# Interleaving the mask and the head products of the attention scores, quarter by quarter

## The chip, the cores and the metric

One Trainium2 chip, one of its cores. The metric is the device time of one execution in microseconds. The program is written out by hand for each engine; semaphores are the only order between engines.

## The reference, cut to what matters

```
x:   (8, 512, 2048)     ctx: (8, 512, 2048)     windows of W = 128 columns, H = 8 heads of dh = 32
q = Wq.LN(x) + bq ; k = Wk.LN(x) + bk ; v = Wv.ctx + bv          # per window
scores[h,i,j] = q_h[:,i] . k_h[:,j] / sqrt(32)                    # 128 x 128 per head and window
scores = where(mask[j] > 0, scores, -1e9)
attn = softmax(scores, axis=j) ; o = gelu(attn . v)
x = x + tanh(g0) * (Wo.o + bo) * mask
x = x + tanh(g1) * (top-8 router over 64 experts of LN(x), mixed biases)
```

The two products that matter here are the masked scores of 8 heads in 16 windows of 8 batches, and the same scores turned (keys in partitions), from which the exponentials are taken.

## The kernel before, in words

The work goes in 64 units of two windows (256 columns). TensorE, and each other engine, runs down one list of ticks (`SLOTS`, `due`), 16 slots to a unit; the order of a unit's steps on TensorE is fixed by that list. For each unit u TensorE does, among other things, these steps:

- `project` (L281 to L283): q and k, `v_mm` (L296 to L298): v, three products of 4-byte data for each tile.
- `scores(u)` (L301 to L321), called S here: for 4 groups g of 32 partitions (four heads' rows of the array, each group with a PSUM bank of its own of 512 columns). First, four matmuls at L312, one for each group, of 32 rows by 512 columns in bf16: they write the mask term of all four quarters of the bank. Then 16 matmuls at L320, 32 rows by 128 columns in 4-byte data: for each quarter (w, m) the four groups in turn, adding q.k. VectorE takes the row maxima from the banks (`top`, L746).
- `turn_max(u)` (L332): the maxima are turned by one bf16 transpose.
- `scores_turned(u)` (L336 to L358), called T here: 16 matmuls at L350, 32 rows by 128 columns in bf16, for all four quarters of all four groups; then 16 at L357, 32 by 128 in 4-byte data. ScalarE takes the exponentials (`expo`, L621).
- `sums` (L366), `weigh` (L380), `project_out` (L398 to L400), `r_turn` (L413), `r_mm` (L425, L426), and once in 8 units the router: `c_turn`, `w_turn` (L447), `mix` (L462, L463).

The profile holds two records, each with a weight load and a matmul, for each 4-byte matmul of L320, L357, L366 and L380, and one for each bf16 one. So S has 4 + 32 matmul records and T has 16 + 32. PSUM is a ring of seven banks, given out in order by `take`; each bank's next writer waits for its last reader. S and T wait for their four banks ahead of each group's first matmul.

Of the kernel before, what the change touches and what calls it, by code (L numbers as in the profile page):

```python
# [13 lines left out]
NB, D, S = 8, 512, 2048  # L14
# [3 lines left out]
W = 128  # L18
# [9 lines left out]
def bf16_parts(v):  # L28
# [19 lines left out]
    S=0, top=2.75, split=5.75, MT=7.5, mt_ev=9, ST=13.5, exp=16.25, DEN=18.25, PV=20.75, rc=19, on=21,  # L48
# [20 lines left out]
def gated_block_kernel(nc, x, ctx, mask, g_x, g_f, wqT, wkT, wvT, woT, bq, bk, bv, bo, wrT, rb, eb, out):  # L69
    with ExitStack() as st:  # L70
        def sb(name, shape, dt=F32):
            return st.enter_context(nc.sbuf_tensor(name, shape, dt))
# [12 lines left out]
        NC, NV, NRW, NR, NO = 2, 4, 3, 7, 3  # L85
# [17 lines left out]
        q32 = [sb(f"q32_{i}", [128, 2, U]) for i in range(2)]  # L103
        k32 = [sb(f"k32_{i}", [128, 2, U]) for i in range(2)]
# [5 lines left out]
        mxT = [sb(f"mxT{i}", [128, W], BF16) for i in range(2)]  # L110
        sel = [sb(f"sel{i}", [128, 4, W], BF16) for i in range(NRW)]
# [11 lines left out]
        ones3 = sb("ones3", [128, 128], BF16)  # L123
# [93 lines left out]
        bank_of = {}  # L217
# [41 lines left out]
        def bank(kind, n):  # L259
            return ring[bank_of[kind, n][0]]  # L260

        @block.tensor
        def _(e):
            def keep_on(o, n):
                for _ in range(n):
                    e.matmul(o, wqk_hi[:, 0, 0:128], eb2[:, 0:512], True, True)
# [34 lines left out]
            def scores(u):  # L301
                if u == 0:
                    e.wait_ge(v_set, V_ONES3)
                e.wait_ge(q_a, u + 1)
                e.wait_ge(k_v, u + 1)
                e.wait_ge(rows_in[u % NRW], 64 * (u // NRW + 1))
                for g in range(4):
                    _, freed, n = bank_of["S", 4 * u + g]
                    if freed:
                        e.wait_ge(freed, n)  # L310
                    head = slice(32 * g, 32 * g + 32)
                    e.matmul(bank("S", 4 * u + g)[:], ones3[head, :], sel[u % NRW][head, :, :].rearrange("p k i -> p (k i)"),  # L312
                             True, False)
                for w in range(2):
                    cols = slice(w * W, (w + 1) * W)
                    for m in range(2):
                        for g in range(4):
                            head = slice(32 * g, 32 * g + 32)
                            o = bank("S", 4 * u + g)[:, (2 * m + w) * W:(2 * m + w + 1) * W]
                            last = e.matmul(o, q32[u % 2][head, m, cols], k32[u % 2][head, m, cols], False, w == 1 and m == 1)  # L320
                last.then_inc(s_pe, 1)  # L321

            def turn_max(u):
# [11 lines left out]
            def scores_turned(u):  # L335
                if u == TU - 1:  # L336
                    _, freed, n = bank_of["ST", 4 * u]
                    e.wait_ge(freed, n)
                    keep_on(bank("ST", 4 * u)[:], 5)
                e.wait_ge(mt_a, u + 1)  # L340
                for w in range(2):
                    for m in range(2):
                        for g in range(4):
                            if w == 0 and m == 0:
                                _, freed, n = bank_of["ST", 4 * u + g]
                                if freed:
                                    e.wait_ge(freed, n)
                            head = slice(32 * g, 32 * g + 32)
                            o = bank("ST", 4 * u + g)[:, (2 * m + w) * W:(2 * m + w + 1) * W]
                            e.matmul(o, sel[u % NRW][head, 2 * m + w, :], mxT[u % 2][head, :], w == 0 and m == 0, False)  # L350
                for w in range(2):
                    cols = slice(w * W, (w + 1) * W)
                    for m in range(2):
                        for g in range(4):
                            head = slice(32 * g, 32 * g + 32)
                            o = bank("ST", 4 * u + g)[:, (2 * m + w) * W:(2 * m + w + 1) * W]
                            last = e.matmul(o, k32[u % 2][head, m, cols], q32[u % 2][head, m, cols], False, w == 1 and m == 1)  # L357
                last.then_inc(st_pe, 1)  # L358

            def sums(u):  # L360
# [104 lines left out]
            for t in TICKS:  # L465
                if t == SPLIT:
                    e.wait_ge(v_set, V_SUM)
                    e.wait_ge(sm_wr, 16)
                    for k in range(SB):
                        last = e.matmul(PR[:, 0:NX], onef[:], wrst[:, k, :], k == 0, k == SB - 1)  # L470
                    last.then_inc(pe_set, 1)
                for u in due(t, C["S"]):
                    scores(u)
# [9 lines left out]
                for u in due(t, C["ST"]):  # L483
                    scores_turned(u)
# [617 lines left out]
```

## Time and the profile before

| | |
|---|---|
| median of three executions | 1338.8 us (1337.76 to 1339.0) |
| the profiled execution | 1338.8 us |
| its span, first to last instruction | 1336.7 us |
| outside the span | 2.1 us |
| mean granted TensorE clock | 0.996 of full speed |
| matmul records on TensorE | 15371 |

The engines are named PE (matmul on TensorE), PEld (its weight loads, beside the matmuls), DVE (VectorE), ACT (ScalarE), POOL (GpSimd). A record's duration on PE reaches from its start to the end of its results' way through the array, so the records of a stream overlap, and what a matmul takes from the stream is the distance from its start to the next one's start.

### The profile page before, as it was taken

To read this page: it belongs to the slowest core of one execution; us is meant where nothing else is said; L and a number is where in the kernel's file an instruction comes from. 1 tells how busy PE (TensorE), PEld (TensorE's weight loads), DVE (VectorE), ACT (ScalarE), POOL (GpSimd) and SP (SyncE) were. 2 spreads that over 40 slices of the span, in tenths; PEclk is the share of its full clock that TensorE was granted. 3 is DMA by queue.
4 is the path that set the end of the run, shared out by engine and by line. 5 is a ranking of instruction groups with operands and counts; after the bars stand their busy time and mean duration, and the time that the engine had idled before them with its cause. 6 is when DMAs were issued, how large, how long until landed. Compare 5 with 4: busy or idle time off the path is not lost.

```text
span 1336.7 us, 38004 instructions
## 1 busy us (share of the span) xinstructions
PE 1281.4 (96%) x15371; PEld 1135.2 (85%) x15371; DVE 999.8 (75%) x1888; ACT 896.1 (67%) x1592; POOL 715.0 (53%) x663
## 2 busy tenths in 40 slices
PE   2899999999999999999999999999999999999986
PEld 2898898888888899798888889888888889979875
DVE  6567768797678966888678876879767896686666
ACT  2466776766686777766667677676668677776654
POOL 2466655456655665456663665545665566545520
PEclk9999999999999999999999999999999999999999
DMA  8331111631117111451114411163112711141003
GB/s 265 97 105 50 34 38 42 206 109 35 40 57 258 34 39 41 131 184 42 34 41 163 151 35 38 42 207 108 37 39 69 246 34 40 40 130 58 26 5 126
DMA packets 120621, 116.17 MB, mean 87 GB/s; under 512 B 11392, under 2 KB 88320, under 8 KB 120320
## 3 DMA queue, kind: packets, MB, share of 16 engines
q1 hardware_dynamic: 119584, 113.74, 27.6%
q8 instruction: 123, 2.02, 0.6%
q14 instruction: 50, 0.41, 0.1%
q10 hardware_dynamic: 864, 0.01, 0.0%
HBM read 80.06 MB, written 33.65 MB: 85 GB/s over the span
## 4 chain that ended last, share of the span: by engine, by line
PE 89%; ACT 4%; DVE 3%; DMA 1%; issue 1%; POOL 1%; SPq 1%; ACTq 0%; DVEq 0%; POOLq 0%
PE ring L281 10%; PE ring L282 9%; PE ring L283 9%; PE ring L398 5%; PE ring L366 5%; PE ring L400 5%; PE ring L399 5%; PE ring L357 4%; PE ring L297 4%; PE ring L296 4%; PE ring L298 4%; PE ring L320 4%; PE ring L380 4%; PE ring L413 4%; PE PR L425 3%; PE ring L462 2%
## 5 line engine op out<-in xcount | busy, mean ns | idle before, releaser
L281 PE MATMUL ring<-z_hi,wqk_hi 128*128 128x256 f32 x1024 | 298.1, 291 | 27.5 <-DVE z_lo L937 23.7
L1018 POOL TENSOR_TENSOR cx_lo<-cx,cx_hi 128x512 fp32r<-128x512 f32 x128 | 165.4, 1292 | 257.8 <-ACT cx_hi L602 257.8
L282 PE MATMUL ring<-z_hi,wqk_lo 128*128 128x256 f32 x1024 | 291.3, 285 | 0.0
L283 PE MATMUL ring<-z_lo,wqk_hi 128*128 128x256 f32 x1024 | 291.1, 284 | 0.0
L281 PEld LDWEIGHTS ring<-z_hi,wqk_hi 128*128 128x128 f32 x1024 | 197.8, 193 | 39.9 <-issue 39.9
L783 DVE SCALAR_TENSOR_TENSOR xt<-ring,cst,mg 128x256 f32<-128x256 f32 x256 | 112.1, 479 | 143.4 <-PE ring L400 143.4
L767 DVE RECIPROCAL o<-ring 128x512 f32<-128x512 f32 x64 | 214.1, 3346 | 1.1 <-PE ring L366 1.1
L1012 POOL TENSOR_TENSOR z_lo<-z,z_hi 128x1024 fp32r<-128x1024 f32 x63 | 151.6, 2406 | 117.6 <-ACT z_hi L586 117.6
L282 PEld LDWEIGHTS ring<-z_hi,wqk_lo 128*128 128x128 f32 x1024 | 198.2, 194 | 0.0
L283 PEld LDWEIGHTS ring<-z_lo,wqk_hi 128*128 128x128 f32 x1024 | 198.1, 193 | 0.0
L1024 POOL TENSOR_TENSOR X<-X,xt 128x512 f32<-128x512 f32 x128 | 163.5, 1280 | 48.7 <-DVE xt L783 38.5
L641 ACT ACTIVATE hc<-X,ln 128x256 f32<-128x256 f32 x256 | 109.2, 497 | 103.2 <-POOL X L1024 103.2
L594 ACT ACTIVATE q<-ring,cst 128x256 f32<-128x256 f32 x64 | 30.5, 476 | 219.1 <-PE ring L283 219.1
L746 DVE TENSOR_REDUCE mx<-ring 128x4 f32<-128x512 f32 x256 | 158.8, 682 | 20.9 <-PE ring L320 20.9
L1028 POOL TENSOR_TENSOR ot_lo<-o,ot_hi 128x512 fp32r<-128x512 f32 x64 | 82.3, 1286 | 135.8 <-ACT ot_hi L633 135.8
L398 PE MATMUL ring<-ot_hi,wo_hi 128*128 128x256 f32 x512 | 150.8, 294 | 3.3 <-POOL ot_lo L1028 3.3
L296 PE MATMUL ring<-wv_hi,cx_hi 128*128 128x256 f32 x512 | 149.8, 293 | 0.0
L400 PE MATMUL ring<-ot_lo,wo_hi 128*128 128x256 f32 x512 | 145.3, 284 | 0.0
L297 PE MATMUL ring<-wv_lo,cx_hi 128*128 128x256 f32 x512 | 144.6, 282 | 0.0
L298 PE MATMUL ring<-wv_hi,cx_lo 128*128 128x256 f32 x512 | 144.4, 282 | 0.0
L399 PE MATMUL ring<-ot_hi,wo_lo 128*128 128x256 f32 x512 | 144.3, 282 | 0.0
L1005 POOL TENSOR_SCALAR z<-X,ln 128x256 f32<-128x256 f32 x252 | 137.9, 559 | 0.0
(134 smaller groups left out, 3035.0 us busy)
## 6 DMA issues: line engine op xcount, KB each, us to landing
cx<-in_ctx SPq DMA_DIRECT2D x128, 256.0 KB, 2.7
out_y<-X SPq DMA_DIRECT2D x128, 256.0 KB, 3.0
X<-in_x SPq DMA_DIRECT2D x112, 256.0 KB, 5.4
mg<-in_mask SPq DMA_DIRECT2D x64, 128.0 KB, 3.2
X<-in_x SPq DMA_DIRECT2D x8, 512.0 KB, 8.3
sel<-rows_d SPq DMA_DIRECT2D x256, 3.0 KB
X<-in_eb SPq DMA_DIRECT2D x2, 512.0 KB, 8.2
X<-in_wqT SPq DMA_DIRECT2D x1, 512.0 KB, 11.3
```

The source lines that it names most:

```text
L281: e.matmul(o, wqk_hi[:, t, cols], z_hi[:, t, :], t == 0, False)
L282: e.matmul(o, wqk_lo[:, t, cols], z_hi[:, t, :], False, False)
L283: last = e.matmul(o, wqk_hi[:, t, cols], z_lo[:, t, :], False, t == DT - 1)
L296: e.matmul(o, cx_hi[:, k, :], wv_hi[:, k, :], k == 0, False)
L297: e.matmul(o, cx_hi[:, k, :], wv_lo[:, k, :], False, False)
L298: last = e.matmul(o, cx_lo[:, k, :], wv_hi[:, k, :], False, k == DT - 1)
L398: e.matmul(o, wo_hi[:, m, cols], ot_hi[:, m, :], m == 0, False)
L399: e.matmul(o, wo_lo[:, m, cols], ot_hi[:, m, :], False, False)
L400: last = e.matmul(o, wo_hi[:, m, cols], ot_lo[:, m, :], False, m == 1)
L767: e.reciprocal(o32[u % NO][:], bank("DEN", u)[:].rearrange("p (m i) -> p m i", m=2)).then_inc(rc_v, 1)
L1018: e.tensor_tensor(cx_lo[:], cx[p % NC][:], f32(cx_hi[:]), ALU.subtract).then_inc(cxlo_g, 1)
L1024: e.tensor_tensor(xs, xs, xt[j][:], ALU.add).then_inc(x1_g, 1)
```

## The change: what it does

Both S and T go quarter by quarter. In S the four bf16 matmuls of 512 columns become 16 of 128 columns. In S and in T each quarter's four bf16 matmuls (one for each group) now stand directly ahead of that quarter's four 4-byte matmuls. Each quarter has its own start and stop flag, where before the start flag stood once for a bank and the stop flag once. The columns that pass through the array, the operands, the banks, the waits and the signals are the same.

```diff
@@ scores(u)
-                for g in range(4):
-                    _, freed, n = bank_of["S", 4 * u + g]
-                    if freed:
-                        e.wait_ge(freed, n)
-                    head = slice(32 * g, 32 * g + 32)
-                    e.matmul(bank("S", 4 * u + g)[:], ones3[head, :], sel[u % NRW][head, :, :].rearrange("p k i -> p (k i)"),
-                             True, False)
                 for w in range(2):
                     cols = slice(w * W, (w + 1) * W)
                     for m in range(2):
                         for g in range(4):
+                            if w == 0 and m == 0:
+                                _, freed, n = bank_of["S", 4 * u + g]
+                                if freed:
+                                    e.wait_ge(freed, n)
                             head = slice(32 * g, 32 * g + 32)
                             o = bank("S", 4 * u + g)[:, (2 * m + w) * W:(2 * m + w + 1) * W]
-                            last = e.matmul(o, q32[u % 2][head, m, cols], k32[u % 2][head, m, cols], False, w == 1 and m == 1)
+                            e.matmul(o, ones3[head, :], sel[u % NRW][head, 2 * m + w, :], True, False)
+                        for g in range(4):
+                            head = slice(32 * g, 32 * g + 32)
+                            o = bank("S", 4 * u + g)[:, (2 * m + w) * W:(2 * m + w + 1) * W]
+                            last = e.matmul(o, q32[u % 2][head, m, cols], k32[u % 2][head, m, cols], False, True)
                 last.then_inc(s_pe, 1)
@@ scores_turned(u)
                 for w in range(2):
+                    cols = slice(w * W, (w + 1) * W)
                     for m in range(2):
                         for g in range(4):
...
-                            e.matmul(o, sel[u % NRW][head, 2 * m + w, :], mxT[u % 2][head, :], w == 0 and m == 0, False)
-                for w in range(2):
-                    cols = slice(w * W, (w + 1) * W)
-                    for m in range(2):
+                            e.matmul(o, sel[u % NRW][head, 2 * m + w, :], mxT[u % 2][head, :], True, False)
                         for g in range(4):
                             head = slice(32 * g, 32 * g + 32)
                             o = bank("ST", 4 * u + g)[:, (2 * m + w) * W:(2 * m + w + 1) * W]
-                            last = e.matmul(o, k32[u % 2][head, m, cols], q32[u % 2][head, m, cols], False, w == 1 and m == 1)
+                            last = e.matmul(o, k32[u % 2][head, m, cols], q32[u % 2][head, m, cols], False, True)
                 last.then_inc(st_pe, 1)
```

## Rows read from the trace of the kernel before

**Rows 1.** The page: busy time by engine, and the chain by engine.

```profile
PE 1281.4 (96%) x15371; PEld 1135.2 (85%) x15371; DVE 999.8 (75%) x1888; ACT 896.1 (67%) x1592; POOL 715.0 (53%) x663
...
PE 89%; ACT 4%; DVE 3%; DMA 1%; issue 1%; POOL 1%; SPq 1%; ACTq 0%; DVEq 0%; POOLq 0%
```

**Rows 2.** Windows: one ordinary unit, S to S; columns: length, busy per engine, clock.

```profile
675.86:694.19 18.33, 18.33 (x235) 16.50 (x235) 14.08 (x28) 12.60 (x24) 11.90 (x12) 1.00 0.13 38
```

**Rows 3.** Timeline, matmuls around S: start, length from first start to last end.

```profile
693.98 0.28 PE L400 MATMUL ring<-ot_lo,wo_hi 128*128 128x256 f32 x1
694.19 0.39 PE L312 MATMUL ring<-sel,ones 32*128 32x512 bf16 x4
694.41 1.06 PE L320 MATMUL ring<-k,q 32*128 32x128 f32 x32
695.40 0.50 PE L425 MATMUL PR<-ht_hi,wr 128*128 128x512 f32 x1
```

**Rows 4.** Timeline, matmuls around T.

```profile
689.63 0.28 PE L298 MATMUL ring<-wv_hi,cx_lo 128*128 128x256 f32 x1
689.84 0.40 PE L350 MATMUL ring<-mxT,sel 32*128 32x128 bf16 x16
690.08 1.11 PE L357 MATMUL ring<-q,k 32*128 32x128 f32 x32
691.12 0.38 PE L398 MATMUL ring<-ot_hi,wo_hi 128*128 128x256 f32 x1
```

**Rows 5.** Timeline in narrow windows inside T: fourth bf16 wave, then 4-byte waves.

```profile
690.02 0.23 PE L350 MATMUL ring<-mxT,sel 32*128 32x128 bf16 x4
690.08 0.33 PE L357 MATMUL ring<-q,k 32*128 32x128 f32 x4
...
690.08 0.45 PE L357 MATMUL ring<-q,k 32*128 32x128 f32 x8
...
690.08 0.56 PE L357 MATMUL ring<-q,k 32*128 32x128 f32 x12
```

**Rows 6.** One line's instructions, whole span: duration min/median/max in ns.

```profile
L320 PE MATMUL ring<-k,q x2048: 267/270/372, 38.9 to 1275.0; 32*128 32x128 f32 x187
...
L350 PE MATMUL ring<-mxT,sel x1024: 214/214/225, 54.0 to 1284.2; 32*128 32x128 bf16 x171
...
L357 PE MATMUL ring<-q,k x2048: 270/270/323, 54.2 to 1285.1; 32*128 32x128 f32 x187
```

**Rows 7.** Timeline, weight loads inside T, in the same moments.

```profile
690.02 0.42 PEld L357 LDWEIGHTS ring<-q,k 32*128 32x128 f32 x12
```

**Rows 8.** Groups of weight loads by line: busy us, mean ns.

```profile
L357 PEld LDWEIGHTS ring<-q,k 32*128 32x128 f32 x2048 | 62.9, 187 | 0.0
...
L380 PEld LDWEIGHTS ring<-P,v 128*32 128x32 f32 x2048 | 57.9, 110 | 34.5 <-issue 33.8 <-DVE xt L783 0.3
...
L350 PEld LDWEIGHTS ring<-mxT,sel 32*128 32x128 bf16 x1024 | 15.2, 92 | 10.7 <-issue 2.6 <-ACT mxT L614 0.7
```

**Rows 9.** Timeline at 55 us, where S follows T directly: matmuls, then loads.

```profile
54.70 0.62 PE L357 MATMUL ring<-q,k 32*128 32x128 f32 x16
55.15 0.38 PE L312 MATMUL ring<-sel,ones 32*128 32x512 bf16 x3
...
54.72 0.41 PEld L357 LDWEIGHTS ring<-q,k 32*128 32x128 f32 x9
55.04 0.10 PEld L312 LDWEIGHTS ring<-sel,ones 32*128 32x128 bf16 x3
```

**Rows 10.** Timeline: a bf16 matmul outside the 32-row groups.

```profile
687.38 0.23 PE L332 MATMUL ring<-idb,mxb 128*128 128x128 bf16 x1
687.45 0.61 PE L413 MATMUL ring<-ident,hc 128*128 128x128 f32 x4
```

**Rows 11.** Waits of PE: us in total, times, longest.

```profile
PE ring L281 <- DVE z_lo L937: 23.7, 1, 23.7
PE ring L462 <- DVE wt_lo L868: 11.7, 8, 1.6
PE ring L281 <- POOL z_lo L1012: 3.7, 1, 3.7
PE ring L398 <- POOL ot_lo L1028: 3.3, 2, 2.6
```

## The prediction

> **What bounds the kernel now.** I read the page first, for who is busy and who is on the chain that ends last. TensorE is busy 96% of the span and holds 89% of the chain; VectorE, next, has 75% [rows 1]. Shares over a whole span can hide stages with another bound, so I then took one ordinary unit by the windows view, from one S to the next: 18.33 us long, TensorE busy in all of it, VectorE 14.08, ScalarE 12.60, GpSimd 11.90 [rows 2]. The reader is to see that nothing in the unit lets TensorE wait, with over 4 us of free time on the next engine. The view of waits says the same from the other side: TensorE's waits are one of 23.7 us and one of 3.7 us at the start, eight of at most 1.6 us ahead of the router's mix, and two for ot_lo near the end [rows 11]. So a nanosecond more or less in TensorE's stream counts once for each unit, 64 times, and the question is only what S and T cost in that stream. That I read from start to start, in the timeline around each block, since the records' own lengths overlap.
>
> S: first start 694.19, the next step's first start 695.40, so 1.21 us. The four long bf16 matmuls run side by side and hold the stream for 694.41 - 694.19 = 0.22 us (512 columns); the 32 records behind them last 1.06 us from first start to last end [rows 3]. With a record of 0.270 [rows 6], the last starts 0.79 us after the first, so 32 records are 8 waves of four, 0.11 us apart. The last wave to the next step is 694.41 + 0.79 = 695.20 to 695.40, 0.20 us: where the array goes from four 32-row groups to one of 128 rows, it takes 0.09 us more than a wave.
>
> T: 689.84 to 691.12, 1.28 us, though the columns are the same as in S [rows 4]. The 16 bf16 matmuls take 690.08 - 689.84 = 0.24, four waves of 0.06; the 4-byte part takes 690.08 to 691.12, 1.04, where S has 0.99. This 0.05 is what the whole prediction turns on.
>
> **Where T loses 0.05 us.** The narrow windows show it [rows 5]. The fourth bf16 wave starts at 690.02. The first 4-byte wave starts at 690.08, but its four records end 0.33 after their start; the second wave ends at 0.45, the third at 0.56. A later record lasts 0.270 and the longest of T lasts 323 ns [rows 6]; the second wave ends 0.45 - 0.33 = 0.12 after the first and the third 0.11 after the second, so the whole delay, 323 - 270 = 53 ns, sits in the first wave. The loads say why. Those of T's first three 4-byte waves start at 690.02 and are done in 0.42 [rows 7]: with 0.187 for one [rows 8] that is 0.23 from the first wave of loads to the third, some 0.11 a wave. They start with the matmul in front of them, never earlier. Behind a 4-byte wave of 0.11 such a load is just covered. Behind a bf16 wave of 0.056 (690.08 - 690.02, less rounding) it is not: 0.11 - 0.056 = 0.054, the 53 ns. In S the wave in front is the one of 512 columns, 0.22 long, which covers the load with room, so S pays nothing.
>
> The opposite turn, 4-byte to bf16, is cheap in its loads: 92 ns in the records against 187 [rows 8]. The trace of before has it once inside the 32-row groups, at 55 us, where S follows T directly: the bf16 loads start at 55.04, with the last 4-byte wave, and the matmuls at 55.15, one wave of 0.11 later [rows 9]. I take nothing for this turn; its upper bound is the 0.09 us that the change between group layouts takes.
>
> **The change part by part.** Removed: in S the one cover of 0.22 us in front of the loads. Added: twelve more bf16 records in S, no more columns. Moved: the bf16 waves, so that each of the four quarters begins with one. Each quarter is now a bf16 wave of 0.056, then a stall of 0.053 for the load, then two 4-byte waves of 0.11.
>
> In S: four bf16 waves are 4 x 0.056 + 0.010 (T's four take 0.24 instead of 0.224, the first being slower) = 0.234 against 0.227 for the long ones (0.22 from the rounded starts; 512 columns at T's rate of 0.056 a quarter would be 0.224): +0.007. Stalls: four instead of none, 4 x 0.053 = +0.212. Sum +0.219, S goes from 1.21 to 1.43 us.
> In T: the bf16 waves are as many and as long as before. Stalls: four instead of one, 3 x 0.053 = +0.159. T goes from 1.28 to 1.44 us.
> Together 0.378 us a unit.
>
> A rule from the Trainium skill beside this: the page TensorE: Matmul & The Clock Gate, in its section on LDWEIGHTS, has the load take its columns divided by 1.2 GHz, which is 107 ns for 128. By it a stall is 107 - 56 = 51 ns, the unit grows by 7 x 0.051 + 0.007 = 0.364 us and the program by 22.9 us over 63 units; by the rows it is the 23.8 us below. The rows measure 0.11 from load to load, so I stay with them.
>
> Costed at nothing: the waits for the banks, which still stand before the first matmul of each group in the first quarter, in the same order; the start and stop flags, of which no row shows a cost. In T the one wave with start flags is also the first after the change of layout, and 0.010 slower than the others; if it were the flags, six more such waves would give 6 x 0.010 x 64 = 3.8 us, my upper bound for them. The other engines: S ends 0.22 us later behind its start, and VectorE's maxima and ScalarE's exponentials begin that much later, but what TensorE asks of them comes later too, and each has more than 4 us free in a unit [rows 2]. What is late next is nothing; the whole unit is longer. Queues of transfers carry nothing of the change.
>
> The sum: the first S comes before the wait of 3.7 us for z_lo, which takes its growth in, and the last T stands before a wait for ot_lo [rows 11]; that leaves 63 of each. 63 x 0.219 + 63 x 0.159 = 13.8 + 10.0 = 23.8 us. The profiled execution took 1338.8 us, 2.1 more than its span, and that is also the median of the three. 1338.8 + 23.8 = 1362.6 us.
>
> Bounds of the terms: the stall from 0.050 (0.11 less a bf16 wave of 0.06, all rounded) to 0.057 (0.113 a wave, which is 0.79 / 7, less 0.056); seven of them, 63 times, give 22.1 to 25.1 and with the 0.4 of the waves 22.5 to 25.6. With the 3.8 us above, 1361 to 1368.
>
> **The rivals.**
> Loads run ahead (the other side). If the loader can use the time of two 4-byte waves to fetch two loads ahead, the next quarter's load is there in time, and the stall that T has now goes too. Place: the start of each quarter. Price: 0.053 x 64 = 3.4 us less, 1335.4 us. It decides if a load can start before the matmul ahead of it in its group has started. Against it: all loads of T's first waves start with that matmul, not sooner [rows 5, 7], although the bf16 loads before were short and left the loader idle.
> The stall is hidden anyway, because the order of the groups shifts against one another and one group's matmul fills another's gap. Then nothing changes: 1338.8. Against it: the four records of a wave start together and are late together [rows 5].
> The turn from 4-byte to bf16 costs a drain. Then each of the six new turns of a unit (three in S, three in T) takes the 0.09 us of a layout change: 6 x 0.09 x 63 = 34 us on top, 1396.6 us. Against it is the one turn in the trace, at 0.11 [rows 9]; it had 512 columns behind it, and it is only one.
> The short bf16 matmuls lose their side-by-side run, or each added pair of load and matmul asks for a slot of its own. The nearest row is the single bf16 matmul of 128 columns at L332, which holds the stream for 687.45 - 687.38 = 0.07 us [rows 10]. Twelve added in S: 12 x 0.066 = 0.79 us a unit, 50 us, with the stalls then covered: about 1389 us. Against it: T's sixteen go four to a wave in 0.24 us [rows 4].
> That last rival has a rule behind it: the same page of the Trainium skill, in its section on the back-to-back issue gap, gives a sustained 81 ns for a matmul of 128 columns with its load and 131 ns for one of 512. By this, 16 short ones for 4 long ones cost 16 x 81 - 4 x 131 = 772 ns a unit and 49 us in all.
>
> **How the numbers follow.** My forecast, stalls of about 53 ns at each quarter and no more than the bounded extras: 0.78. Drain at each turn: 0.06. A slot for each added pair: 0.04. Something between forecast and these, a part of a drain or a part of the stall: 0.03. Loads ahead: 0.05. Hidden: 0.04. The predicted time is the forecast's, 1362.6 us. Its own bounds, 1361 to 1368, hold most of 0.78; to have 8 in 10 I open them for the in-between cases, a third of the stalls covered at the low end (1338.8 + 16 = 1355) and a fifth of a drain at each turn at the high end (1362.6 + 34 / 5 = 1369.4): 1355 to 1370. A difference under 0.2%, 2.7 us, is about what a measurement of this kernel cannot tell from none. Slower by more: 0.78 + 0.06 + 0.04 + 0.03 = 0.91. Within it: 0.04. Faster by more than 0.2%: 0.05, the rival of the loads, whose 3.4 us is 0.25%.
>
> **What would show each step.** In the profile after, around an ordinary unit: S from its first start to the next step's 1.43 us, T 1.44, the unit 18.33 + 0.38 = 18.71, with TensorE busy in all of it and its waits as before. The 4-byte records of L320 and L357 would have 323 ns in one of two, so their means go to about (270 + 323) / 2 = 297; if they stay near 270, there are no stalls. Bf16 waves would start 0.11 after the second 4-byte wave of the quarter before; 0.20 there would be the drain. If bf16 records start one by one 0.06 apart, it is the slots. I am wrong above all if the turn from 4-byte to bf16, for which I have one row, costs more when it comes three times in a block, or if the stall, which I have from one place in T, is not paid again in each quarter.

## The result and the profile after

The changed kernel takes 1362.2 us (median of six, 1360.31 to 1362.91) against 1338.66 us before in the same comparison: 1.0173 times, 95% interval 1.0163 to 1.0183. It is slower by 23.5 us; 1362.6 us was forecast.

The page of the profile after has 768 more matmul records, 12 for each unit, and 24.4 us more of busy TensorE (1305.8 against 1281.4 in [rows 1]). TensorE's share of the span stays 96%, and the busy time of each other engine stays within 1 us:

```profile
span 1361.6 us, 39540 instructions
PE 1305.8 (96%) x16139; PEld 1160.9 (85%) x16139; DVE 1000.7 (73%) x1888; ACT 896.3 (66%) x1592; POOL 715.5 (53%) x663
```

One ordinary unit of after by the windows view, from S to S, as in [rows 2]:

```profile
689.22:707.91 18.69, 18.69 (x247) 16.87 (x247) 14.08 (x28) 12.60 (x24) 11.92 (x12) 1.00 0.13 37
```

The unit is 18.69 us long where it was 18.33. TensorE is still busy in all of it, and the others have the same work as before, to 0.02 us. So the time is in TensorE's own stream. The timeline around S of after, which answers to [rows 3]:

```profile
689.00 0.28 PE L399 MATMUL ring<-ot_lo,wo_hi 128*128 128x256 f32 x1
689.22 0.23 PE L317 MATMUL ring<-sel,ones 32*128 32x128 bf16 x4
689.28 0.45 PE L321 MATMUL ring<-k,q 32*128 32x128 f32 x8
689.56 0.23 PE L317 MATMUL ring<-sel,ones 32*128 32x128 bf16 x4
689.62 0.45 PE L321 MATMUL ring<-k,q 32*128 32x128 f32 x8
689.89 0.23 PE L317 MATMUL ring<-sel,ones 32*128 32x128 bf16 x4
...
690.28 0.45 PE L321 MATMUL ring<-k,q 32*128 32x128 f32 x8
690.66 0.50 PE L424 MATMUL PR<-ht_hi,wr 128*128 128x512 f32 x1
```

S now takes 690.66 - 689.22 = 1.44 us (1.21 before). A wave is here four matmuls, one for each 32-row group, that run side by side. A quarter takes 689.89 - 689.56 = 0.33 us from its bf16 wave to the next one; the record of its first 4-byte wave starts 0.06 after the bf16 wave. Two 4-byte waves need 0.22 of the 0.33; the other 0.11 is the short bf16 wave (0.056) and the stall (0.053), which the profile counts in the first 4-byte record. The weight loads of the same moments show where the stall sits:

```profile
689.23 0.31 PEld L321 LDWEIGHTS ring<-k,q 32*128 32x128 f32 x8
689.45 0.11 PEld L317 LDWEIGHTS ring<-sel,ones 32*128 32x128 bf16 x4
689.56 0.31 PEld L321 LDWEIGHTS ring<-k,q 32*128 32x128 f32 x8
```

The 4-byte loads start with the bf16 wave (689.23), two waves of them follow one another, and the bf16 loads of the next quarter start 0.22 later (689.45), so each wave of 4-byte loads takes 0.11. The bf16 matmuls follow their loads by 0.11 (689.56), which is the stream of the last 4-byte wave. The stream stands still where a load of 0.11 has only the bf16 wave of 0.06 to run beside.

T of after, answering to [rows 4, 5], has the same shape and the same length, 704.84 - 703.40 = 1.44 us (1.28 before):

```profile
703.40 0.24 PE L352 MATMUL ring<-mxT,sel 32*128 32x128 bf16 x4
703.46 0.45 PE L356 MATMUL ring<-q,k 32*128 32x128 f32 x8
703.74 0.23 PE L352 MATMUL ring<-mxT,sel 32*128 32x128 bf16 x4
...
704.46 0.45 PE L356 MATMUL ring<-q,k 32*128 32x128 f32 x8
704.84 0.39 PE L397 MATMUL ring<-ot_hi,wo_hi 128*128 128x256 f32 x1
```

The groups of matmuls by line give the mean of a 4-byte record, 297 ns in both blocks. With the undelayed half at 270, the other half is 2 x 297 - 270 = 324 on average, a stall of 54.

```profile
L321 PE MATMUL ring<-k,q 32*128 32x128 f32 x2048 | 93.0, 297 | 0.0
L356 PE MATMUL ring<-q,k 32*128 32x128 f32 x2048 | 92.9, 297 | 0.0
```

### The profile page after: what moved, and what is told of

The parts are those of the page before. It is cut to its first block, busy times and chain, and to the rows that moved or that the text cites. A ratio compares the mean times of both kernels' runs of the same rounds, so it can differ in the third digit from the quotient of the medians.

```text
span 1361.6 us, 39540 instructions
## 1 busy us (share of the span) xinstructions
PE 1305.8 (96%) x16139; PEld 1160.9 (85%) x16139; DVE 1000.7 (73%) x1888; ACT 896.3 (66%) x1592; POOL 715.5 (53%) x663
## 4 chain that ended last, share of the span: by engine, by line
PE 89%; ACT 4%; DVE 3%; DMA 1%; issue 1%; SPq 1%; POOL 1%; ACTq 0%; DVEq 0%; POOLq 0%
PE ring L281 10%; PE ring L282 9%; PE ring L283 9%; PE ring L397 5%; PE ring L356 5%; PE ring L321 5%; PE ring L365 5%; PE ring L398 5%; PE ring L399 5%; PE ring L296 4%; PE ring L297 4%; PE ring L298 4%; PE ring L379 4%; PE ring L412 3%; PE PR L424 3%; PE ring L461 2%
## 5 line engine op out<-in xcount | busy, mean ns | idle before, releaser
L281 PE MATMUL ring<-z_hi,wqk_hi 128*128 128x256 f32 x1024 | 298.7, 292 | 28.0 <-DVE z_lo L936 24.5
L281 PEld LDWEIGHTS ring<-z_hi,wqk_hi 128*128 128x128 f32 x1024 | 197.9, 193 | 40.4 <-issue 40.4
L296 PE MATMUL ring<-wv_hi,cx_hi 128*128 128x256 f32 x512 | 150.0, 293 | 0.0
## 6 DMA issues: line engine op xcount, KB each, us to landing
X<-in_wqT SPq DMA_DIRECT2D x1, 512.0 KB, 11.7
```

The costliest lines, as they stand in the source:

```text
L281: e.matmul(o, wqk_hi[:, t, cols], z_hi[:, t, :], t == 0, False)
L296: e.matmul(o, cx_hi[:, k, :], wv_hi[:, k, :], k == 0, False)
```

## The experiments

All but the last change only the order or the cut of the bf16 and 4-byte matmuls of S and T, or the flags on them. "Stall" is the delay of a 4-byte wave behind a bf16 wave. "Load theory" is the prediction's: a 4-byte load starts no earlier than the matmul in front of it in its group, and what that matmul does not cover is a stall.

**One block at a time.** First S in the order of the change with T as before, then T with S as before.

```diff
-                for g in range(4):
...
-                    e.matmul(bank("S", 4 * u + g)[:], ones3[head, :], sel[u % NRW][head, :, :].rearrange("p k i -> p (k i)"),
-                             True, False)
...
+                            e.matmul(o, ones3[head, :], sel[u % NRW][head, 2 * m + w, :], True, False)
```

```diff
-                            e.matmul(o, sel[u % NRW][head, 2 * m + w, :], mxT[u % 2][head, :], w == 0 and m == 0, False)
-                for w in range(2):
-                    cols = slice(w * W, (w + 1) * W)
-                    for m in range(2):
+                            e.matmul(o, sel[u % NRW][head, 2 * m + w, :], mxT[u % 2][head, :], True, False)
```

> S goes quarter by quarter as in the change, T stays as it was. Load theory (a 4-byte weight load of 0.11 us starts with the matmul in front of it, and a bf16 wave of 0.056 us covers only half): S pays four stalls of 53 ns, so S grows from 1.215 to 1.44 us, 0.227 x 63 = 14 us, about 1353 us; T unchanged at 1.279. Pieces theory (each short bf16 matmul costs a slot of its own): nearly the whole change, 1362 us, lies here, since T had sixteen short ones before. If S and T act on one another through the waits of other engines, the parts will not add up to the whole.

> T goes quarter by quarter as in the change, S stays as it was. Load theory: three more stalls of 53 ns, T from 1.279 to 1.44 us, 0.162 x 63 = 10 us, about 1349 us. Pieces theory: no more pieces than before in T, so no change, 1339 us. This run is what tells the two apart.

S alone: 1352.84 us, ratio 1.0107 (1.0093 to 1.0121), +14.8 us against 1338.0. T alone: 1347.19 us, ratio 1.0066 (1.0053 to 1.0080), +9.2 us. Together 24.0, and the change as a whole is 23.5. T has as many pieces as before and pays; the theory of a slot for each piece falls. In T alone the means by line tell the blocks apart:

```profile
L355 PE MATMUL ring<-q,k 32*128 32x128 f32 x2048 | 92.9, 297 | 0.0
L320 PE MATMUL ring<-k,q 32*128 32x128 f32 x2048 | 69.2, 270 | 0.0
```

**S cut in quarters, but not interleaved.**

```diff
-                for g in range(4):
...
-                    e.matmul(bank("S", 4 * u + g)[:], ones3[head, :], sel[u % NRW][head, :, :].rearrange("p k i -> p (k i)"),
-                             True, False)
+                for w in range(2):
+                    for m in range(2):
+                        for g in range(4):
+                            e.matmul(o, ones3[head, :], sel[u % NRW][head, 2 * m + w, :], w == 0 and m == 0, False)
                 for w in range(2):
                     cols = slice(w * W, (w + 1) * W)
...
```

> S alone: sixteen bf16 matmuls of 128 columns in place of four of 512, but all of them ahead of the 4-byte ones, as T has it; nothing interleaved. Load theory: one stall of 53 ns and 7 to 11 ns for the waves, S 1.279 us, 0.064 x 63 = 4.0 us, about 1342.7 us. Pieces theory: 12 x 0.066 = 0.79 us a unit, about 1389 us. A theory in which it is interleaving as such that costs: no change, 1338.8 us.

1341.82 us, ratio 1.0023 (1.0014 to 1.0031), +3.8 us; 4.0 was expected, of one stall a unit and slightly slower bf16 waves. The timeline of S has the shape of T before [rows 4]: 1.28 us from 678.48 to 679.76.

```profile
678.48 0.40 PE L316 MATMUL ring<-sel,ones 32*128 32x128 bf16 x16
678.72 1.11 PE L323 MATMUL ring<-k,q 32*128 32x128 f32 x32
679.76 0.50 PE L428 MATMUL PR<-ht_hi,wr 128*128 128x512 f32 x1
```

It cost without any interleaving, because the last piece ahead of the 4-byte loads got short.

**S interleaved in two halves of 256 columns.**

```diff
+                for m in range(2):
+                    for g in range(4):
+                        e.matmul(bank("S", 4 * u + g)[:, 2 * m * W:(2 * m + 2) * W], ones3[head, :],
+                                 sel[u % NRW][head, 2 * m:2 * m + 2, :].rearrange("p k i -> p (k i)"), True, False)
+                    for w in range(2):
...
+                            last = e.matmul(o, q32[u % 2][head, m, cols], k32[u % 2][head, m, cols], False, w == 1)
```

> S alone, interleaved in two halves: a bf16 wave of 256 columns, then the four 4-byte waves of its two quarters, and the same again. Load theory: a bf16 wave of 256 columns holds the stream for 0.11 us and so covers the load; no stall, S 1.22 to 1.23 us, at most 1 us in all, 1338.8 to 1340 us. Fixed price for each turn from bf16 to 4-byte: one or two of 53 ns, 1342 to 1345.5 us. Price of interleaving two element types (a partial drain at the turn back from 4-byte to bf16): a gap over 0.11 us ahead of the second bf16 wave.

1338.70 us, ratio 1.0004 (0.9995 to 1.0013): no difference. Interleaved, and with a start flag twice in a bank, S takes 677.25 - 676.03 = 1.22 us:

```profile
676.03 0.29 PE L314 MATMUL ring<-sel,ones 32*128 32x256 bf16 x4
676.15 0.62 PE L321 MATMUL ring<-k,q 32*128 32x128 f32 x16
676.59 0.28 PE L314 MATMUL ring<-sel,ones 32*128 32x256 bf16 x4
676.70 0.62 PE L321 MATMUL ring<-k,q 32*128 32x128 f32 x16
677.25 0.50 PE L426 MATMUL PR<-ht_hi,wr 128*128 128x512 f32 x1
```

The bf16 wave holds the stream for 0.12 and 0.11 us (in the second half 676.70 - 676.59), as long as a wave of 4-byte loads takes, and the mean of the records at L321 is 271 ns. This is the run that decides: the same turns between the two types, with a longer wave in front, cost nothing. A fixed price for a turn is out.

**The flags.** The order of the change with start and stop once in a bank, in S (shown) and in T.

```diff
-  e.matmul(o, ones3[head, :], sel[u % NRW][head, 2 * m + w, :], True, False)
+  e.matmul(o, ones3[head, :], sel[u % NRW][head, 2 * m + w, :], w == 0 and m == 0, False)
...
-  last = e.matmul(o, q32[u % 2][head, m, cols], k32[u % 2][head, m, cols], False, True)
+  last = e.matmul(o, q32[u % 2][head, m, cols], k32[u % 2][head, m, cols], False, w == 1 and m == 1)
```

> The changed kernel with the start flag only on the first bf16 matmul of each bank and the stop flag only on the last 4-byte one, as before; the order of the change. Load theory: the flags cost nothing, same time as the changed kernel, 1362 us, means of the 4-byte records 297 ns. Flag theory (a start in each quarter costs some 10 ns or more): 1358 us or less.

1362.62 us, ratio 1.0181 (1.0166 to 1.0196); the changed kernel has 1.0173 (1.0163 to 1.0183). The flags cost nothing that can be measured. The slower first bf16 wave of T, which the prediction had bounded with them, goes with the change of layout: in T of after every quarter has a start flag, and its first bf16 wave lasts 0.24 us, the later ones 0.23.

**Half as many turns.** Two bf16 waves of 128 columns, then the four 4-byte waves of the two quarters, twice in S and twice in T.

```diff
                 for w in range(2):
                     for m in range(2):
...
                             e.matmul(o, ones3[head, :], sel[u % NRW][head, 2 * m + w, :], w == 0 and m == 0, False)
+                    for m in range(2):
                         for g in range(4):
```

> S and T interleaved by pairs of quarters: two bf16 waves of 128 columns, then the four 4-byte waves of these two quarters, twice. Load theory: two stalls a block: S 1.215 + 0.007 + 2 x 0.053 + up to 0.010 = 1.33 to 1.34 us, T 1.279 + 0.053 = 1.33 us; 0.17 x 63 = 10.7 us, less what comes back elsewhere in the unit (the full change kept 0.367 of its 0.389 us), about 1349 us. The mean of the 4-byte records is 270 + 53/4 = 283 ns. Any theory in which the price is for the first turn only, or for the number of bf16 pieces: 1362 us.

1348.63 us, ratio 1.0075 (1.0060 to 1.0090), +10.1 us, and 283 ns for the mean of the records in both blocks. T takes 678.03 - 676.70 = 1.33 us, with two stalls:

```profile
676.70 0.29 PE L353 MATMUL ring<-mxT,sel 32*128 32x128 bf16 x8
676.82 0.67 PE L358 MATMUL ring<-q,k 32*128 32x128 f32 x16
677.32 0.28 PE L353 MATMUL ring<-mxT,sel 32*128 32x128 bf16 x8
677.43 0.67 PE L358 MATMUL ring<-q,k 32*128 32x128 f32 x16
678.03 0.38 PE L399 MATMUL ring<-ot_hi,wo_hi 128*128 128x256 f32 x1
```

Beside the halves above it isolates the cause: the same 0.12 us of bf16 stream stands ahead of the 4-byte matmuls, once as one wave of 256 columns (no stall) and once as two of 128 (a stall). Only the wave directly in front covers the load.

Two more explanations fall with these runs. The price is not for the number of matmuls: this run has as many as the changed kernel and costs 13.6 us less. Nor does the 4-byte wave wait for the bf16 result of its own columns in the bank: here and in the halves these were begun the same 0.12 us before, and in T of before [rows 5] three other waves lie between, with the same stall of 53 ns.

**A still shorter wave in front.** Each bf16 wave of S (shown) and T as two.

```diff
-  e.matmul(o, ones3[head, :], sel[u % NRW][head, 2 * m + w, :], True, False)
+  e.matmul(o[:, 0:64], ones3[head, :], sel[u % NRW][head, 2 * m + w, 0:64], True, False)
+  for g in range(4):
...
+  e.matmul(o[:, 64:128], ones3[head, :], sel[u % NRW][head, 2 * m + w, 64:128], False, False)
```

> The changed kernel with each bf16 matmul of 128 columns cut into two of 64, as two waves of four in each quarter, same columns in all. Load theory: the 4-byte load now starts only with the second short wave of 0.027 us, so the stall grows from 53 to some 80 ns, 27 ns x 8 quarters x 63 = 13.6 us above the changed kernel, about 1376 us, and the first 4-byte record of a quarter lasts 350 ns instead of 323. Fixed price for each turn: the records stay at 323 ns and the time near 1362 us, plus what the pieces cost.

1375.37 us, ratio 1.0277 (1.0260 to 1.0294), +36.9 us. The forecast was 1376. The 4-byte records of S now have a mean of 311 ns, the longest 355:

```profile
L325 PE MATMUL ring<-k,q 32*128 32x128 f32 x2048 | 99.8, 311 | 0.0
L325 PE MATMUL ring<-k,q x2048: 270/310/355, 38.9 to 1312.5; 32*128 32x128 f32 x187
```

Half the records are delayed, so they last 2 x 311 - 270 = 352 ns on average. So the stall is 82 ns behind 64 columns, 54 behind 128, about none behind 256 or 512.

**The 4-byte matmuls first in each quarter,** in S (shown) and in T.

```diff
-  e.matmul(o, ones3[head, :], sel[u % NRW][head, 2 * m + w, :], True, False)
+  e.matmul(o, q32[u % 2][head, m, cols], k32[u % 2][head, m, cols], True, False)
   for g in range(4):
...
-  last = e.matmul(o, q32[u % 2][head, m, cols], k32[u % 2][head, m, cols], False, True)
+  last = e.matmul(o, ones3[head, :], sel[u % NRW][head, 2 * m + w, :], False, True)
```

> The changed order turned round inside each quarter: the four 4-byte matmuls first (with the start flag), then the four bf16 ones, in S and in T. Load theory: three turns from bf16 to 4-byte a block instead of four, one stall of 53 ns less, but the block now opens with a 4-byte load that nothing in its layout covers; before, L425 behind S lasts 0.50 instead of 0.39 us, so that opening costs 0.105 instead of 0.010. Sum +0.042 us a block, +0.084 a unit, 5 us above the changed kernel, about 1367 us. If the opening load is covered by the step before: 3 stalls, 1362 - 0.126 x 63 / 1.2, about 1355 us. A price for each quarter, whatever stands first: 1362 us.

1366.63 us, ratio 1.0213 (1.0197 to 1.0228); 1367 was expected. The timeline of S shows the dearer opening and the three stalls:

```profile
690.87 0.50 PE L317 MATMUL ring<-k,q 32*128 32x128 f32 x8
691.20 0.23 PE L321 MATMUL ring<-sel,ones 32*128 32x128 bf16 x4
691.26 0.45 PE L317 MATMUL ring<-k,q 32*128 32x128 f32 x8
...
692.20 0.23 PE L321 MATMUL ring<-sel,ones 32*128 32x128 bf16 x4
692.36 0.50 PE L424 MATMUL PR<-ht_hi,wr 128*128 128x512 f32 x1
```

The opening pair of 4-byte waves holds the stream for 0.33 instead of 0.22 us: its load has nothing in its own layout to run beside. A bf16 wave is the cheaper opener.

**What the traces point to: fewer changes of layout.** A layout is the part of the array that one matmul takes: all of it, a group of 32 rows, or a group of 32 columns. The order before changes between layouts six times a unit, and where 4-byte data of the full array come next it pays an uncovered load too. Two of these stand around `r_mm`, four matmuls of the full array between S (32-row groups) and the sums (32-column groups). Here S and T stay as before, and `r_mm` moves next to the projections, but for each batch's last unit.

```diff
                     for u in due(t, C["R"] + C["hT_gap"] * a):
-                        r_mm(u, a)
+                        if u % NU == NU - 1:
+                            r_mm(u, a)
+                    for u in due(t, C["PV"] + 32 + 0.125 * a):
+                        if u % NU < NU - 1:
+                            r_mm(u, a)
```

> The kernel before, with S and T as they were. Only the four matmuls of r_mm (L425, L426; 128 rows) move from between S and the sums to after the weighing, next to the projections of the same layout, in 56 of 64 units (not in a batch's last, whose logits are wanted at once). By what the traces show of a change of layout (0.20 us from start to start where a wave takes 0.11, and 0.50 instead of 0.39 us for the first record behind it, whose load nothing covers), one change and one uncovered load go: 0.09 + 0.10 = 0.2 us a unit, 11 us in all, about 1328 us. Rival: the sums now come 1.13 us sooner behind T, and wait for the exponentials, which end 1.85 us before the sums start; if ScalarE or VectorE is late, the gain is lost there, 1338 us.

1328.19 us, ratio 0.9924 (0.9910 to 0.9938): faster than both kernels, by 9.7 us against the runs of before beside it (1337.9). The timeline from S to the projections, and the unit by the windows view:

```profile
670.75 0.39 PE L312 MATMUL ring<-sel,ones 32*128 32x512 bf16 x4
670.98 1.06 PE L320 MATMUL ring<-k,q 32*128 32x128 f32 x32
671.96 1.06 PE L366 MATMUL ring<-P,ones 128*32 128x512 f32 x8
672.85 1.06 PE L380 MATMUL ring<-P,v 128*32 128x128 f32 x32
673.83 0.50 PE L425 MATMUL PR<-ht_hi,wr 128*128 128x512 f32 x1
...
674.87 0.28 PE L281 MATMUL ring<-z_hi,wqk_hi 128*128 128x256 f32 x1
```

```profile
670.75:688.87 18.12, 18.12 (x235) 16.57 (x235) 14.08 (x28) 12.61 (x24) 11.90 (x12) 1.00 0.13 39
```

From S's start to the first projection it is 674.87 - 670.75 = 4.12 us; before, with the same matmuls, it was 680.08 - 675.86 = 4.22, and the first projection (680.08, record 0.39 long) then paid an uncovered load that it no longer pays (0.28):

```profile
678.21 1.06 PE L366 MATMUL ring<-P,ones 128*32 128x512 f32 x8
679.09 1.06 PE L380 MATMUL ring<-P,v 128*32 128x128 f32 x32
680.08 0.39 PE L281 MATMUL ring<-z_hi,wqk_hi 128*128 128x256 f32 x1
```

The unit went from 18.33 to 18.12 us; TensorE stays busy in all of it, so the sums, 1.1 us earlier, do not wait. Over 56 units that would be 11.8 us, and 9.7 was measured. In the traces 46 of the 63 distances from S to S shrank by 0.21 us, 9.5 us in all. The unit after a batch's last one did not, though its `r_mm` moved too (two lines of its timeline, then its windows line):

```profile
247.24 0.50 PE L462 MATMUL ring<-eb,wt_hi 128*128 128x512 f32 x1
248.38 1.06 PE L366 MATMUL ring<-P,ones 128*32 128x512 f32 x8
245.86:265.28 19.42, 19.42 (x238) 17.34 (x238) 14.69 (x24) 12.04 (x23) 9.74 (x10) 1.00 0.70 210
```

Its `mix` steps, of the full array, stand between S and the sums as well, so the change of layout and the uncovered load (0.50) stay with them: 19.42 us, where the kernel before takes 19.40:

```profile
247.46:266.86 19.40, 19.40 (x238) 17.34 (x238) 14.69 (x24) 12.02 (x23) 9.72 (x10) 1.00 0.71 211
```

## Why the prediction was right, point by point

- *TensorE bounds the kernel, and its stream counts once a unit.* Right: the unit grew from 18.33 to 18.69 us with TensorE busy in all of it, and the router's waits stayed at 11.7 us. The waits that were to take in the first S and the last T did so: z_lo went from 3.7 to 3.5 us (3.5 in S alone, 3.7 in T alone), ot_lo from 3.3 to 3.1 (3.3 in S alone, 3.1 in T alone). So 63 of each was the right count.
- *The stall of 53 ns is a weight load behind too short a wave.* Shown, not only argued: 82 ns behind 64 columns, 54 behind 128, none behind 256, one stall a block when the short wave is last of four, two in pairs, four in the change. The sizes that load theory gives are 0.11 - 0.028 = 0.082 (a wave of 64 columns taken as half of one of 128) and 0.11 - 0.056 = 0.054.
- *S pays four more stalls, T three.* Right: S alone cost 14.8 us and T alone 9.2, against 13.8 and 10.0 in the sum. S was expected at 1.43 us and is 1.44, T at 1.44 and is 1.44.
- *The turn from 4-byte to bf16 is free.* Right: the next bf16 wave starts 0.11 after its loads, which start with the last 4-byte wave. There is no drain, and the halves show it with the time unchanged.
- *The flags cost nothing.* Right (1.0181 with once a bank, 1.0173 with once a quarter, intervals overlapping). What had been bounded at 3.8 us is not there.
- *The unit grows by 0.378 us.* Slightly off: S and T grew by 0.23 + 0.16 = 0.39, and the unit by 0.36. Some 0.02 to 0.03 us a unit came back elsewhere. Part of it is in the q products, from the first L281 to L296, 2.96 us in after (693.65 to 696.61) where before has 683.06 - 680.08 = 2.98. Why is open; no run was made for it. That the sum (23.8 us) and the measurement (23.5) lie so close is therefore partly luck: the blocks grew by slightly more than forecast, and a term that the prediction did not have gave it back. The six executions of the changed kernel alone spread over 2.6 us.

```profile
693.65 0.39 PE L281 MATMUL ring<-z_hi,wqk_hi 128*128 128x256 f32 x1
...
696.61 0.28 PE L296 MATMUL ring<-wv_hi,cx_hi 128*128 128x256 f32 x1
```
- *The rivals.* Loads that run ahead: no, in the traces shown no 4-byte load starts before the matmul in front of it; the prediction's "with" is too strict only for the load behind a stalled record, which starts about 0.06 us after that record, once the first load is through. Hidden: no, both blocks grew. Slots for pieces: no (T alone, S cut in front). Drain: no. By the rate that the Trainium skill gives (TensorE: Matmul & The Clock Gate, back-to-back issue gap: 81 ns for 128 columns, 131 for 512) the sixteen short ones in S would have cost, as an estimate, 49 us; S cut in front measures 3.8 us, four groups side by side, so this case does not agree with it.

## What to carry to other kernels

Where TensorE bounds the kernel, read the start-to-start times, and ask of each weight load which matmul directly ahead of it, in the same layout, covers it: here a 4-byte load of 128 columns takes 0.11 us; a wave of 256 bf16 columns in front covered it, or a 4-byte wave, and one of 128 columns did not. So keep one long cheap matmul last before a run of costly loads, and cut or interleave it only as far as each piece still covers; its total length does not help. The same look finds the larger sums: each change of array layout costs about 0.09 us and an uncovered load of 0.10, so steps of one layout belong side by side, and a step that is moved gains only where nothing else keeps the change of layout in place.

## What the runs showed of the hardware that was not expected

The stream of a whole unit is so even that sums of some nanoseconds hold: one stall of 53 ns, read from two durations of one line, gave S and T of after to 0.01 us. What precedes a load decides more than how much precedes it: 0.12 us of bf16 stream covers a 4-byte load as one wave and not as two. And a block of another step changes a later one slightly: the q products run 0.02 us shorter behind the longer S, for a reason that stays open.
